# A fused two-layer sequence kernel: the last 512 tokens as two chunks of 256, with new instruction orders

### What does this kernel compute?

```python
x = layernorm(x + ssm(x))          # scan over tokens: h = exp(dt*A)*h + input; y = h . C + Dp*u, 16 states per channel
x = layernorm(x + routed_ffn(x))   # base + shared rank 16 + top 2 of 6 routed rank-16 experts
x = layernorm(x + attention(x))    # 16 heads with the same keys and queries (width 16), causal softmax, values 256
x = layernorm(x + lora_ffn(x))     # for each of 2 experts: top_v * relu(x Wi + lora) Wo, inner width 1024
return x
```

```python
def step(h, inp):
    dtt, ut, bt, ct = inp
    dA = dtt[:, :, None] * A
    h = jnp.exp(dA) * h + jnp.einsum('bdn,bn,bd->bn', dA, bt, ut)[:, None, :]
    y = jnp.einsum('bdn,bn->bd', h, ct) + Dp * ut
    return (h, y)
...
att = jnp.where(causal[None, None, :, :], att, -jnp.inf)
att = jax.nn.softmax(att, axis=-1)
```

### Which lines change?

The last chunk of 512 tokens becomes two chunks of 256, each with a life of its own, so that there are nine chunks. Their scans, loads, products and sums are 256 columns wide in place of 512, and twice as many. Every function takes its sizes from `CHUNKS`, so that no function is edited. All order tables are written anew, the ones of the first seven chunks and of the weights too; the tables of chunk 7 get shorter and those of chunk 8 are added.

```diff
-CHUNKS = (4, 4, 4, 4, 4, 4, 4, 4)
+CHUNKS = (4, 4, 4, 4, 4, 4, 4, 2, 2)
...
 POOL_WEIGHTS = (
-    24.5, 24.75,
+    8.5, 19.667,
 )
...
 POOL_LIFE = (
...
-    (122.75, 125.667, 128, 128.5, 129.25,),
-    (128.25, 128.75, 129.5, 129.75, 130,),
+    (124.5, 133.5, 139.5, 144.25, 145.25,),
+    (144, 144.5, 144.75, 145.5, 146.5,),
+    (145, 145.75, 146, 146.25, 146.75,),
 )
 ACT_WEIGHTS = (
-    3.333, 3.667, 5.5, 12.333, 12.667,
+    2.4, 2.6, 2.8, 7.667, 10.333,
 )
...
 PE_WEIGHTS = (
-    2.167, 2.5, 2.667, 9.4, 9.8,
+    2.333, 2.5, 2.667, 2.833, 4.333,
 )
...
 DVE_WEIGHTS = (
-    -0.5, 8.5, 11.167, 11.833, 12.5,
+    -0.5, 2.667, 4.333, 4.667, 12.75,
 )
...
```

More of the change, by code:

```diff
@@ L49 @@
 POOL_WEIGHTS = (
-    24.5, 24.75,
+    8.5, 19.667,
 )
 POOL_PRE = (
-    11.5, 27.333, 42.333, 56.5, 75.25, 91.667, 122.25,
+    10.5, 26.667, 43.667, 59.667, 76.5, 93.6, 108.5, 129.5,
 )
 POOL_LIFE = (
[L56 to L61, removed]
-    (122.75, 125.667, 128, 128.5, 129.25,),
-    (128.25, 128.75, 129.5, 129.75, 130,),
+    (19.333, 26.333, 27.5, 35.667, 51.5,),
+    (35.333, 43.333, 47.5, 59.333, 76.75,),
+    (53.5, 61.5, 63.5, 78.5, 93.2,),
+    (76.25, 80.5, 93.8, 95.5, 110.5,),
+    (93.4, 97.333, 97.667, 109.5, 125.5,),
+    (106.5, 111.5, 116.5, 127.5, 142.5,),
+    (124.5, 133.5, 139.5, 144.25, 145.25,),
+    (144, 144.5, 144.75, 145.5, 146.5,),
+    (145, 145.75, 146, 146.25, 146.75,),
 )
 ACT_WEIGHTS = (
-    3.333, 3.667, 5.5, 12.333, 12.667,
+    2.4, 2.6, 2.8, 7.667, 10.333,
 )
 ACT_PRE = (
-    2.333, 2.667, 7.5, 9.5, 11.333, 11.667, 18.5, 21.25, 25.5, 26.667, 29.167, 34.5, 36.5, 41.5, 45.083, 45.417,
-    49.5, 52.667, 57.2, 60.091, 60.636, 66.5, 68.2, 73.5, 76.111, 76.556, 82.571, 85.375, 88.25, 89.4, 93.167,
-    98.75, 100.857, 106.75, 108.8, 109.778,
[3 rows of a table added]
 )
 ACT_LIFE = (
[24 rows of a table removed]
[26 rows of a table added]
 )
 PE_WEIGHTS = (
-    2.167, 2.5, 2.667, 9.4, 9.8,
+    2.333, 2.5, 2.667, 2.833, 4.333,
 )
 PE_PRE = (
[3 rows of a table removed]
[3 rows of a table added]
 )
 PE_LIFE = (
[33 rows of a table removed]
[35 rows of a table added]
 )
 DVE_SUMS = (
-    11.333, 17.5, 28.1, 32.667, 43.667, 49.444, 59.875, 67.625, 75.5, 82.143, 91.5, 98.333, 106.333, 115.667,
-    123.727, 129.25,
+    12.5, 18.5, 27.5, 34.333, 43.167, 51.444, 59.286, 65.667, 73.857, 82.5, 91.25, 98.75, 107.667, 113.5, 122.25,
+    127.714, 136.667, 148.5,
 )
 DVE_WEIGHTS = (
-    -0.5, 8.5, 11.167, 11.833, 12.5,
+    -0.5, 2.667, 4.333, 4.667, 12.75,
 )
 DVE_PRE = (
-    2.5, 7.5, 11.5, 11.667, 18.333, 21.25, 28.2, 28.4, 33.333, 39.167, 43.5, 44.25, 49.889, 52.5, 59.375, 59.625,
-    67.125, 68.857, 76.125, 76.625, 82.571, 86.5, 92.2, 92.6, 98.5, 100.5, 109.167, 110.25,
+    2.333, 7.5, 11.5, 12.25, 17.5, 19.333, 27.75, 29.667, 35.25, 39.167, 43.667, 45.25, 51.222, 51.778, 59.429,
+    60.5, 69.333, 73.429, 76.4, 76.8, 90.25, 93.227, 93.773, 94.5, 98.25, 101.667, 108.8, 109.429, 117.75, 122.375,
+    124.25, 127.143,
 )
 DVE_LIFE = (
[20 rows of a table removed]
[19 rows of a table added]
 )
```

### What does the profiler show before the change?

One profiled execution on the slowest core, in us unless ns is written; L12 is line 12 of the kernel. 1 busy time (PEld: TensorE's weight loads), 2 busy tenths in 40 slices (PEclk: granted clock), 3 DMA queues, 4 the chain that ended last, 5 costly groups with the idle time before them and its releaser, 6 DMA issues. The chain is left out here.

```text
span 850.6 us, 11054 instructions
## 1 busy us (share of the span) xinstructions
PE 746.6 (88%) x3862; PEld 528.7 (62%) x3862; DVE 602.8 (71%) x1074; ACT 457.0 (54%) x780; POOL 405.6 (48%) x326
## 2 busy tenths in 40 slices
PE   6666587699989899999999999999999998999685
PEld 2222153367746765777757776766787887878574
DVE  2677988898798789878987888899974623371122
ACT  2464555676466665658636775567556233523232
POOL 3376869583855474838437665458543000101000
PEclk9879789989999999999999999999999998999798
DMA  6855654654543463454325635435410000000000
GB/s 199 237 147 161 181 143 136 164 149 115 161 112 111 129 163 109 130 160 135 101 74 145 181 100 124 128 90 166 117 25 25 0 2 1 25 1 26 0 1 25
DMA packets 53340, 89.29 MB, mean 105 GB/s; under 512 B 6739, under 2 KB 14021, under 8 KB 53285
## 3 DMA queue, kind: packets, MB, share of 16 engines
q1 hardware_dynamic: 49060, 84.40, 36.2%
q10 hardware_dynamic: 4224, 4.19, 1.5%
HBM read 79.73 MB, written 8.85 MB: 104 GB/s over the span
## 5 line engine op out<-in xcount | busy, mean ns | idle before, releaser
L588 POOL TENSOR_TENSOR hst<-hst,c_rep 128x1024 f32<-128x1024 f32 x128 | 302.5, 2366 | 33.5 <-DVE hst L1394 22.4
L1394 DVE TENSOR_TENSOR_SCAN hst<-bar,state,ib 128x512 f32<-128x512 f32 x192 | 232.5, 1262 | 12.1 <-ACT bar L724 7.8
L724 ACT ACTIVATE bar<-bar,a_nl 128x512 f32<-128x512 f32 x256 | 169.6, 716 | 28.9 <-DMA bar<-dt_rows 28.0
L1126 PE MATMUL gb<-vc,pring 128*128 128x257 f32 x544 | 129.8, 381 | 2.1 <-DVE rows_tm L1517 2.1
L1179 PE MATMUL gb<-w_out,mid 128*128 128x256 f32 x512 | 121.8, 382 | 0.0
L602 POOL TENSOR_TENSOR rstd<-veps,mhalf 128x4 f32<-128x4 f32 x24 | 24.3, 1012 | 193.3 <-DVE veps L1419 193.3
L1126 PEld LDWEIGHTS gb<-vc,pring 128*128 128x128 f32 x544 | 98.5, 190 | 15.0 <-ACT pring L788 2.4
L1179 PEld LDWEIGHTS gb<-w_out,mid 128*128 128x128 f32 x512 | 93.8, 190 | 18.1 <-issue 6.3
L1526 DVE SCALAR_TENSOR_TENSOR mid<-aring,sgn,gb 128x512 f32<-128x512 f32 x64 | 47.5, 742 | 63.5 <-ACT gb L798 50.7
L793 ACT ACTIVATE aring<-gb,absv 128x512 f32<-128x512 f32 x64 | 43.8, 687 | 88.6 <-PE gb L901 88.0
L899 PE MATMUL gb<-xf_h,w_i_h 128*128 128x256 f32 x256 | 78.0, 304 | 5.8 <-DVE mid L1526 5.8
(11 more groups left out here) (201 smaller groups left out, 1205.9 us busy)
## 6 DMA issues: line engine op xcount, KB each, us to landing
bar<-dt_rows SPq DMA_DIRECT2D x256, 256.0 KB, 3.6
x_pre<-in_x SPq DMA_DIRECT2D x8, 512.0 KB, 4.4
dt_rows<-sp_a SPq DMA_DIRECT2D x16, 256.0 KB, 3.7
out_x<-rows_tm ACTq DMA_DIRECT2D x8, 512.0 KB, 3.2
b_sb<-bc_rows SPq DMA_DIRECT2D x7, 256.0 KB, 5.7
c_rep<-bc_rows SPq DMA_DIRECT2D x7, 256.0 KB, 6.0
vc<-in_w_i_t SPq DMA_DIRECT2D x1, 1024.0 KB, 5.1
w_out<-in_w_out_t SPq DMA_DIRECT2D x1, 1024.0 KB, 8.6
```

The costliest lines, as they stand in the source:

```text
L588: pool.tensor_tensor(h, h, c_rep[:, g % 2, 0:w].unsqueeze(1).to_broadcast([P, 2, w]), ALU.mult).then_inc(pr_ok, 1)
L724: nc.scalar.activation(h, h, ACT.Exp, scale=a_nl[:, w:w + 1]).then_inc(bar_ok, 1)
L1126: mm = nc.tensor.matmul(att(ql)[:, 0:D + 1], pring[:, k % 2, e * D + ql * P:e * D + (ql + 1) * P], vc[:, key_at(r, kt), :], start=(kt == 0 ...
L1394: V.tensor_tensor_scan(hst[:, k % RING, e, 0:cols(g)], bar[:, (g * TILES + o) % SLOTS, 0:cols(g)], ib[:, 0:cols(g)], 0.0 if starts(g) else ...
```

### What were the times without the change?

| what | value |
|---|---|
| median of 3 runs (lowest to highest) | 854.99 us (853.01 to 859.27) |
| the profiled execution, its span | 852.53 us, 850.6 us |
| TensorE matmul busy | 746.6 us (88%) |
| VectorE busy | 602.8 us (71%) |
| ScalarE busy | 457.0 us (54%) |
| GpSimd busy | 405.6 us (48%) |
| granted TensorE clock, mean | 0.958 |

### Did it help?

Change in run time: +2.1%.

| | before | after |
|---|---|---|
| median of 4 runs (lowest to highest), us | 855.13 (853.01 to 859.27) | 872.73 (869.16 to 878.59) |
| ratio, 95% interval | | 1.0214 [1.0167, 1.0261] |
| span of the profiled execution, us | 850.6 | 870.0 |
| granted TensorE clock, mean | 0.958 | 0.940 |

The kernel became 2.1% slower. The work did not grow: TensorE's matmuls, each counted at the spacing of its shape at full clock, come to 679.6 us before and 679.7 us after. Nor did TensorE's idle time grow in sum: 850.6 - 746.6 = 104.0 us before, and 870.0 - 765.6 = 104.4 us after by the two pages. What grew is its busy time, by 19.0 us for the same work, at the lower mean clock. The executions agree: the clock was 0.935 to 0.946 in the four of the changed kernel, and 0.946 to 0.961 in the 28 of the kernel before that were timed beside the experiments.

A forecast was written before the change was run, and what follows sets the result against it. The prediction took TensorE, alone with the last chunk's work, to bound the kernel's end. Savings of about 1, 2, 1.7 and 3 us, less 1 to 2 us of costs, gave 6 to 7 us off 855: 848 us, range 837 to 858.

The forecast's parts named there:

- The end is bound by TensorE with only the last chunk's work, and a shorter last chunk shortens it: From 780 us on: TensorE sets the time yet idles 21.4 us; with the split only 256 tokens end alone.
- Activations, statistics and normalization halve: Norm after attention: four 2.08 us activations become two, about 1 us less; final statistics and normalization halve, 1.7 us less.
- In sum 6 to 7 us less: Whole kernel: savings at the end, less 1 to 2 us for another hand-over and narrower TensorE instructions; 855 to about 848.
- the filling of holes between the two halves and in the first norm: Last FFN alone for half as long, some 2 us back; gap in the last chunk's first norm, an estimated 3 us.
- The new orders of the first seven chunks may add or take a few more, and nothing in the rows gives their sign: Rewritten order tables before the split part: a few us either way, sign unknown from the cited profile rows.
- a decay ring bound by latency with half-width scans: Six slots turn over under 4 us, loads need 3.6; scans end 10 us later, about 862 us; slower by over 1%: 0.14.

### Why was the prediction wrong?

The prediction was 848 us (837 to 858), from savings at the end; measured were 872.73 us, 2.1% slower than before.

**The main cause is the new instruction order of the first 300 us, not the split.** Put alone on the old kernel, with eight whole chunks, the first 270 us of the new order gave 873.21 us against 853.75, a ratio of 1.0231 [1.0184, 1.0278]; the whole change gave 1.0214. In the changed kernel TensorE reached the first 200 us of its work (of 680, counted at full clock) at 314.1 us in place of 299.7. Some 7 us of the loss of the partial kernel come from the joint where its new lists meet the old ones; 10 us were lost before the joint. The mirror test points the same way, but weakly: with the old order of the first 270 us put back, the changed kernel took 866.31 us against 855.36, a ratio of 1.0138 [1.007, 1.0206], with a joint of its own; in its trace TensorE's idle time over the first 200 us of work fell from 67.7 to 63.9 us, and its busy time for this work did not (248.5 us against 246.4).

**The mechanism.** In the first 200 us of its work TensorE is not the limit: in the kernel before it was idle for 61.8 of 299.7 us. In the changed kernel it was idle for 67.7 of 314.1 us, 5.9 us more, and busy for 246.4 in place of 237.9 us with the same work, 8.5 us more, at a granted clock of 0.90 in place of 0.92. The waiting is what the order sets: over this work it was 67.7 to 70.6 us in four kernels with the new start and 60.4 to 61.8 us in three with the old one. The busy time was 242.0 to 251.6 and 237.7 to 244.2 us. These ranges overlap, so that the new order also lowers the clock at the start is likely but not shown; of the 14 us between the means of the two groups, 8.5 are waiting and 5.6 busy time. The waits that grew, over the same work, are those for one line of the dt preparation on VectorE (8.4 us in place of 2.1), for the weights of the routed experts (7.5 in place of 2.2) and for a load of x (4.8 us, before none). In the second, 1.5 us went to scans placed ahead of the ranks, 2.0 us to one step that ran beside a GpSimd product, and the other 1.7 us are taken by sums that the old list has in this place and the new one has not. The waits for the activations of the first norm shrank, from 7.9 to 2.2 us, and those for GpSimd's products did not grow (11.3 in place of 12.7).

**Why it was never won back.** From 300 to 740 us TensorE was busy for 421.35 of 440 us in the kernel before, at a clock of 0.99. In the kernel with the new start alone the same stretch, 20 us later, took 421.49 us of 440 with 2345 matmul records in place of 2344. The new order lets scans run ahead in the middle (up to 17 us earlier), but TensorE has little waiting left there to lose.

**The second loss is 10.5 us near 690 us.** The kernel before does the scores and 12 maxima of the seventh chunk between the FFN steps of the sixth; in the changed kernel they come when that FFN is over, and for that piece of work TensorE is idle for 4.3 us in place of 0.7 and busy for 32.3 us in place of 25.4, at a clock of 0.85 in place of 1.00. Late scans are neither needed for it nor enough: with the new orders and no split the last scan ended at 664.1 us and the maxima still ran behind that FFN, from 700.1 us; with the split and the old orders it ended at 688.3 us and they ran between its steps. An unsplit kernel with the new late orders has the same hole (36.1 us for a piece of work of 26.1 before), and a split kernel with the old orders for the first seven chunks nearly lacks it (27.4), so this too goes with the orders. Moving the scores alone forward did not close it: the scans then ended at 700.7 us and the hole moved.

Step by step:

- *The end is bound by TensorE with only the last chunk's work, and a shorter last chunk shortens it*: right. Idle time in the last 70 us fell from 21.4 to 16.2 us.
- *Activations, statistics and normalization halve*: right, 2.08 to 1.10, 1.42 to 0.77 and 2.07 to 1.09 us, 2.6 us together.
- *In sum 6 to 7 us less*: too much. The work behind the 600th us of it took 107.3 in place of 109.1 us, 1.8 us less, and 3.6 us less if counted from the 575th, where the two kernels' orders differ. The halves add up to 2.6 us, so the filling of holes between the two halves and in the first norm, 5 us in the sum, brought little.
- *The new orders of the first seven chunks may add or take a few more, and nothing in the rows gives their sign*: **this is the step that failed.** It priced the largest part of the diff at nothing in the sum. Measured: +14.4 us in the first 200 us of work and +10.5 us near 690 us, less 5.5 us elsewhere.
- *The risk on the other side, a decay ring bound by latency with half-width scans*: not seen. Half loads land in 2.6 us, and VectorE's idle time before all scans but each chunk's first was 11.4 us against 12.1, with 3.5 of it before the half-width ones. The time that it gave, 862 us, was too low as well.

The sign could not have been read from the profile before, since it had no row of the new order. That much was at stake could have been read: between 60 and 200 us TensorE was busy for only 105.6 of 140 us, so another order could win or lose there; from 300 to 740 us it was 96% busy, so another order could win little, and could lose, as 14 to 22 us in the kernels that join old and new lists near 550 us show.

**What stays open**: whether the split by itself, with orders that fit it, would win. The three kernels that join old and new lists near 550 us lost 14 to 22 us about it (155.4 to 163.2 us for a piece of work of 141.5), so none of them prices the split; the cleanest reading is that of the tail, 1.8 us. Open is also how much of the lower clock follows from the new waits: over the whole kernel TensorE's idle time was equal (104.0 and 104.4 us) and its busy time 19.0 us longer, but no run changed the clock without the order.

### What carries over to other kernels?

When a diff rewrites the order of fixed per-engine lists, treat that rewrite as the change and the named idea as the detail: ask first in which stretch TensorE is not full, because what is lost there (14 us here) shifts everything behind it, and a stretch at 96% gives none of it back. Compare two such kernels at equal amounts of work and not at equal times; it shows in one table where the time went. This holds for waits too: in the stretch from 60 to 200 us those for GpSimd's products seem to have grown, from 7.1 to 11.3 us, and over equal work they shrank, from 12.7 to 11.3. Split each difference into idle and busy time; the idle time of equal starts agreed within 3 us, the busy time only within 10. And do not build a test by splicing two complete lists in the middle, as the joint cost as much as the effect; transplant the start alone and compare ahead of the joint.

### What did the runs show of the hardware?

- A VectorE step of the ranks, 144 elements wide, usually 0.31 us, took 2.35 us in the changed kernel (121.42 to 123.77 us), over a GpSimd product that ran from 121.09 to 123.60. In the unsplit kernel with new orders, and in the old kernel with the new start, another step of the same width took 2.45 us (119.32 to 121.77 and 119.33 to 121.78) over a product that ran from 119.23 to 121.61. In the kernel before the ranks fell behind the end of a product (110.76 to 113.11), and no step was stretched. Whether that overlap is the cause was only read from the times. The Trainium skill ("SBUF — State Buffer", section "Terms") says that VectorE and GpSimd share one pair of ports, held by one of them for a whole instruction. These three cases agree with it; but scans of 1.2 us run beside products all the time and are not stretched, so it does not hold VectorE up in every operation. The stretched steps read both of their inputs from SBUF, the scans read one of theirs (`ib`) from PSUM.
- Half the columns cost more than half the time: a scan of 512 columns took 1260 ns, one of 256 took 728 ns (58%), and a load of 128 KB landed in 2.6 us against 3.6 us for 256 KB.
- The same program start, in profiles of several kernels that share it, differed by up to 9 us in the first 300 us (312.4 to 321.1 us for the same 200 us of work). All of it lay in TensorE's busy time (242.2 and 251.6 us, at a granted clock of 0.91 and 0.88), and none in its idle time (70.2 and 69.5 us). By contrast a stretch of 440 us behind it, the same in two kernels, agreed within 0.2 us of busy time.
